# A state-space scan with a mixture-of-experts layer: increment of the state in its own PSUM bank and step, one of two exponentials loaded by DMA, mask folded into the difference product

## The diff under test

- The block of spread cumulated sizes is no longer made per chunk. In the prologue ScalarE takes the exponential of all cumulated sizes once (`e_first`), they go to DRAM (`e_rows`), and DMA broadcasts them over the partitions into LE, half a sequence at a time (`load_e`), after the chunks that read that half. The first chunk of a sequence needs none.
- The `exp` step writes one block: most of the mask is now part of the difference product (rows 15 and up of `csl` and `csr` hold a triangle and the mask), and a product over 14 columns per head adds what is left. ScalarE takes the exponential of 512 columns in place of 1024.
- The freed bank takes the increment of the state (`apart`), in a step `upd` of its own, which can run ahead of `state`. The last sequence keeps the increment in `state`.
- STEPS has a new order. GpSimd fills `csl` and `csr` by copies in place of memsets.

```diff
     PT = 2 * MT
     NP = NM // 2
     WEIGH = 8
+    NSIZE = 3 + 3 * H
 
     u_v = dram["u"].rearrange("s (t p) d -> p (s t) d", p=P)
     out_v = out.rearrange("s (t p) d -> p (s t) d", p=P)
...
         s1 = [le_flat[:, k * TN:(k + 1) * TN] for k in range(12)]
         csp = le_flat[:, 12 * TN:14 * TN].bitcast(bf16)[:, 0:3 * TN].rearrange("p (k n) -> p k n", k=3)
         tri = le_flat[:, 14 * TN:14 * TN + P]
+        e_first = le_flat[:, 15 * TN:16 * TN]
         mask_f = le_flat[:, 16 * TN:16 * TN + P]
         rows_f = le_flat[:, 18 * TN:18 * TN + H * P + P]
...
         dt_cols = tail_bank[:, 0:NT * H]
         cs_cols, tot_cols = bt_bank[:, 0:NT * H], bt_bank[:, NT * H:2 * NT * H]
         turn_bank = [sx_bank, ys_bank]
+        apart = exp_bank[:, 1, 0:INTER]
+
+        def is_last(s):
+            return s == NSEQ - 1
+
         hbuf = [exp_bank[:, k, :] for k in range(2)]
 
         def turned_in(i):
...
+        e_rows = nc.dram_tensor("e_rows", (1, NT * H * P), f32, kind="Internal").ap()
-        names = """started first_consts consts consts_cast zeroed fixed_in rows_out
+        names = """started first_consts consts consts_cast zeroed fixed_in rows_out e_out
-            xdt_done m_done ch_done xw_done sd_done c_done s_ready y_done
+            xdt_done m_done ch_done xw_done sd_done c_done u_done s_ready y_done
+        e_in = [sem(f"e_in{k}") for k in range(2)]
...
         STEPS = [
             ('job', 0),
-            ('chunk', 0), ('conv', 0),
-            ('chunk', 1), ('conv', 1), ('state', 0), ('square', 1), ('exp', 4), ('conv', 2), ('sum', 1),
-            ('chunk', 2), ('outproj', 1), ('ms', 1), ('chain', 1), ('exp', 5), ('job', 1), ('conv', 3), ('exp', 6),
-            ('newton', 1), ('state', 1), ('conv', 4), ('exp', 7), ('apply', 1), ('conv', 5),
-            ('chunk', 3), ('state', 2), ('silu', 0), ('job', 4), ('back', 0), ('state', 3), ('gate', 0), ('job', 2),
-            ('chunk', 4), ('exp', 8), ('x1', 1), ('conv', 6), ('outproj', 0), ('square', 0), ('conv', 7),
-            ('chunk', 5), ('silu', 1), ('sum', 0), ('conv', 8), ('exp', 9), ('state', 4), ('ms', 0), ('chain', 0),
-            ('job', 3),
-            ('chunk', 6), ('conv', 9), ('exp', 10), ('conv', 10), ('logits', 0), ('conv', 11), ('newton', 0),
-            ('state', 5), ('silu', 2),
-            ('chunk', 7), ('apply', 0), ('job', 5), ('x1', 0), ('state', 6), ('silu', 3), ('back', 1), ('exp', 11),
-            ('state', 7), ('logits', 1), ('gate', 1),
+            ('chunk', 0), ('exp', 4), ('conv', 0),
+            ('chunk', 1), ('conv', 1), ('state', 0), ('conv', 2), ('square', 1), ('sum', 1), ('upd', 0),
+            ('outproj', 1), ('exp', 5),
+            ('chunk', 2), ('ms', 1), ('exp', 6), ('chain', 1), ('job', 1), ('conv', 3), ('upd', 1), ('state', 1),
+            ('conv', 4), ('conv', 5), ('exp', 7), ('exp', 8), ('newton', 1),
+            ('chunk', 3), ('silu', 0), ('state', 2), ('upd', 2), ('job', 4), ('state', 3), ('apply', 1), ('gate', 0),
+            ('chunk', 4), ('job', 2), ('upd', 3), ('square', 0), ('x1', 1), ('back', 0), ('conv', 6),
+            ('chunk', 5), ('exp', 9), ('upd', 4), ('sum', 0), ('conv', 7), ('state', 4), ('outproj', 0), ('conv', 8),
+            ('ms', 0), ('chain', 0), ('job', 3),
+            ('chunk', 6), ('exp', 10), ('conv', 9), ('silu', 1), ('conv', 10), ('logits', 0), ('upd', 5), ('exp', 11),
+            ('newton', 0), ('apply', 0), ('state', 5), ('conv', 11),
+            ('chunk', 7), ('silu', 3), ('state', 6), ('upd', 6), ('back', 1), ('job', 5), ('silu', 2), ('state', 7),
+            ('gate', 1), ('logits', 1), ('x1', 0),
         ]
...
             for k in range(3):
                 sp.dma_start(cs_rows[k, :].rearrange("(a r l) -> r a l", a=2, l=P),
                              csp[:, k, :].rearrange("p (a l) -> p a l", a=2)).then_inc(S["rows_out"], 16)
+            sp.wait_ge(S["pre_exp"], 6)
+            sp.dma_start(e_rows[0, :].rearrange("(a r l) -> r a l", a=2, l=P),
+                         e_first.rearrange("p (a l) -> p a l", a=2)).then_inc(S["e_out"], 16)
             sp.wait_ge(S["rows_out"], 48)
+            sp.wait_ge(S["e_out"], 16)
 
             def load_rows(s, half):
...
                     src = cs_rows[k, at:at + HT * H * P].rearrange("(t h l) -> h t l", t=HT, h=H)
                     sp.dma_start(csl[3 + H * k:3 + H * k + H, to, :], src).then_inc(cs_in[half], 16)
 
+            def load_e(s, half):
+
+                HT = TPS // 2
+                lo = 1 - half
+                at = (s * TPS + half * HT + lo) * (H * P)
+                src = e_rows[:, at:at + (HT - lo) * H * P].rearrange("o (t n) -> o t n", n=H * P)
+                sp.dma_start(LE[:, half * HT + lo:(half + 1) * HT, 0, :], src.to_broadcast([P, HT - lo, H * P])
+                             ).then_inc(e_in[half], 16)
+
             load_rows(0, 0)
             load_rows(0, 1)
+            sp.wait_ge(S["p0_tr"], NM)
+            sp.wait_ge(S["consts_cast"], 7)
+            sp.wait_ge(S["fixed_in"], 16 * (TPS + 1))
+            load_e(0, 0)
+            load_e(0, 1)
 
             def emit(s, par, scan, proj, prev, only=None):
                 for what, k in steps(scan, proj, prev, only):
...
                         sp.wait_ge(S["de_done"], s * TPS + (half + 1) * TPS // 2)
                         sp.wait_ge(cs_in[half], (s + 1) * 64)
                         load_rows(s + 1, half)
+                    elif what == "state" and proj and k % (TPS // 2) == TPS // 2 - 1:
+                        half = k // (TPS // 2)
+                        sp.wait_ge(S["c_done"], s * TPS + k + 1)
+                        sp.wait_ge(e_in[half], (s + 1) * 16)
+                        load_e(s + 1, half)
 
             def of_pair(i):
                 return gd[i, :, :]
...
                                          ).then_inc(S["pre_exp"], 1)
                     nc.scalar.activation(tot_all[:, :, :].rearrange("p t h -> p (t h)"), tot_cols, ACT.Exp
                                          ).then_inc(S["pre_exp"], 1)
+                if k == 4:
+                    act.wait_ge(S["pre_dve"], 14)
+                    nc.scalar.activation(e_first, tail_bank[:, 0:TN], ACT.Exp).then_inc(S["pre_exp"], 1)
 
             def emit(s, par, scan, proj, prev, only=None):
                 for what, k in steps(scan, proj, prev, only):
...
                     elif what == "exp":
                         act.wait_ge(S["de_done"], T + 1)
                         wait(act, "c_done", (s - 1) * TPS + k + 1)
-                        nc.scalar.activation(LE[:, k % TPS, :, :], exp_bank[:, :, :], ACT.Exp).then_inc(S["exp_done"], 1)
+                        nc.scalar.activation(LE[:, k % TPS, 1, :], exp_bank[:, 0, :], ACT.Exp).then_inc(S["exp_done"], 1)
                     elif what == "chunk":
                         act.wait_ge(S["bt_done"], T + 1)
                         wait(act, "c_done", T - 1)
...
                 src = first_in(g, n)
                 if j < NPAIR:
                     wait(act, "hg_done", g * NPAIR + j - 1)
+                    if g == 0 and j == 1:
+                        act.wait_ge(S["s_ready"], (NSEQ - 1) * (TPS - 1))
                     nc.scalar.activation(hbuf[j % 2], src[:, :], ACT.Gelu, bias=b1[:, j:j + 1]
                                          ).then_inc(S["gelu_done"], 1)
                 else:
...
             nc.gpsimd.memset(three_halves[:, :], 1.5).then_inc(S["zeroed"], 1)
             nc.gpsimd.memset(w2[:, NPAIR, :], 0.0).then_inc(S["zeroed"], 1)
             nc.gpsimd.memset(hs[:, :, :], 0.0).then_inc(S["zeroed"], 1)
-            nc.gpsimd.memset(csl[:, :, :], 0.0).then_inc(S["zeroed"], 1)
-            nc.gpsimd.memset(csr[:, :, :], 0.0).then_inc(S["zeroed"], 1)
-            nc.gpsimd.memset(first3[:, :], 0.0).then_inc(S["zeroed"], 1)
-            pool.wait_ge(S["zeroed"], 7)
+            pool.wait_ge(S["zeroed"], 4)
 
             def casts():
 
                 pool.wait_ge(S["first_consts"], 96)
                 pool.wait_ge(S["consts"], 16 * len(loads))
+                nc.gpsimd.tensor_copy(maskb[:, :], mask_f).then_inc(S["consts_cast"], 1)
+                nc.gpsimd.tensor_copy(csr[:, :, :].rearrange("p t (h l) -> p (t h) l", h=H),
+                                      mask_f.unsqueeze(1).to_broadcast([P, TPS * H, P])).then_inc(S["consts_cast"], 1)
+                nc.gpsimd.tensor_copy(csl[:, :, :], tri.unsqueeze(1).to_broadcast([P, TPS, P])).then_inc(S["consts_cast"], 1)
                 nc.gpsimd.tensor_copy(fixed[0:3 + 3 * H, :], rows_f[0:3 + 3 * H, :]).then_inc(S["consts_cast"], 1)
-                nc.gpsimd.tensor_copy(first3[0:3, :], rows_f[0:3, H * P:H * P + P]).then_inc(S["consts_cast"], 1)
                 nc.gpsimd.tensor_copy(identb[:, :], ident[:, :]).then_inc(S["consts_cast"], 1)
-                nc.gpsimd.tensor_copy(maskb[:, :], mask_f).then_inc(S["consts_cast"], 1)
                 for c in range(2):
```

(46 more changed lines are left out.)

## The computation

```python
xBC = _silu(_causal_conv1d(xBC, conv_w, conv_b))
dt = jax.nn.softplus(dt + dt_bias)
A_cum = jnp.cumsum(Adt, -1)
L = jnp.exp(_segsum(Adt))                      # exp(cs[l] - cs[s]) for s <= l, else 0
scores = jnp.einsum('bcln,bcsn->bcls', Cc, Bc)
Y_diag = jnp.einsum('bhcls,bcshp->bclhp', scores[:, None] * L, X)
decay_states = jnp.exp(A_cum[..., -1:] - A_cum)
states = jnp.einsum('bcln,bhcl,bclhp->bchpn', Bc, decay_states, X)
...
Y_off = jnp.einsum('bcln,bchpn,bhcl->bclhp', Cc, states, jnp.exp(A_cum))
return (Y_diag + Y_off).reshape(b, s, h, p)
```

## Baseline

| | before |
|---|---|
| median of 3 runs | 620.7 us (618.57 to 620.8) |
| profiled execution | 621.33 us, span 619.1 us |
| granted TensorE clock, mean | 0.947 |
| busy over the span: PE, VectorE, ScalarE, GpSimd | 521.0, 448.0, 385.1, 347.8 us |
| busy from 224 to 276 us (52 us, mid scan): PE, VectorE, ScalarE, GpSimd | 47.26, 40.71, 39.15, 32.20 us |
| granted clock in that stretch, data moved by DMA | 1.00, 18 GB/s |
| loads of 512 KB from `gates`, broadcast to the partitions | 5.7 and 6.5 us to landing |

### One profiled run, no edit

How to read it: one execution, slowest core, us unless ns; L and a number is a source line. 1 busy time by engine, 2 the same in 40 slices (tenths; PEclk the granted TensorE clock), 3 DMA queues, 4 the chain that set the end, 5 groups by cost and what they waited for, 6 DMA issues and landing times.

```text
span 619.1 us, 10825 instructions
## 1 busy us (share of the span) xinstructions
PE 521.0 (84%) x3390; PEld 355.8 (57%) x3390; DVE 448.0 (72%) x1311; ACT 385.1 (62%) x609; POOL 347.8 (56%) x799
## 2 busy tenths in 40 slices
PE   0779357979989889989989989986996899999993
PEld 0558114646656656656656656664774577777773
DVE  5681508769879779779779779778775677777655
ACT  0773546765876876876876876884334565565652
POOL 5852004546656656656656656657866355555443
PEclk9996559989999999999999999997997999999998
DMA  9500000000000000000000000000601667666641
GB/s 249 115 2 7 13 6 2 1 20 3 19 20 3 19 19 4 19 20 3 19 20 3 19 20 3 18 19 3 156 18 40 140 154 173 157 146 146 160 109 51
DMA packets 35971, 32.69 MB, mean 53 GB/s; under 512 B 7131, under 2 KB 25356, under 8 KB 35915
## 3 DMA queue, kind: packets, MB, share of 16 engines
q1 hardware_dynamic: 34667, 31.53, 20.4%
q10 hardware_dynamic: 1248, 0.48, 0.3%
HBM read 23.05 MB, written 4.65 MB: 45 GB/s over the span
## 4 chain that ended last, share of the span: by engine, by line
PE 43%; DVE 25%; POOL 11%; ACT 10%; issue 9%; DMA 2%; SPq 1%; POOLq 0%; DVEq 0%; ACTq 0%
DVE xbc L986 10%; PE proj L1309 8%; PE proj L1363 8%; PE sx_bank L1390 5%; PE ys_bank L1291 4%; PE ys_bank L1390 4%; DVE st L887 3%; DVE LE L974 3%; POOL xn_tile L792 2%; ACT LE L570 2%; DVE Xdt L967 2%; ACT L570 2%; PE ys_bank L1282 1%; PE tail_bank L1247 1%; DVE mv L890 1%
## 5 line engine op out<-in xcount | busy, mean ns | idle before, releaser
L986 DVE SCALAR_TENSOR_TENSOR xbc<-proj,cw,xbc 128x1021 f32<-128x1021 f32 (+2 forms) x90 | 115.0, 1278 | 13.3 <-ACT xbc L581 11.9
L1309 PE MATMUL proj<-xT_all,w_in 128*128 128x512 f32 x180 | 93.5, 644 | 15.8 <-DVE xbc L986 15.2
L773 POOL TENSOR_TENSOR Xw<-Xdt,dec_all 128x256 f32<-128x256 f32 x56 | 34.4, 614 | 125.6 <-DVE Xdt L967 125.6
L570 ACT ACTIVATE LE<-exp_bank 128x1024 f32<-128x1024 f32 x64 | 65.6, 1024 | 23.4 <-PE exp_bank L1262 23.2
L644 ACT ACTIVATE exp_bank<-proj,b 128x512 f32<-128x512 f32 x64 | 42.4, 663 | 48.5 <-PE proj L1363 37.3
L766 POOL TENSOR_TENSOR LE<-LE,xbc 128x512 f32<-128x512 f32 x56 | 71.3, 1273 | 0.0
L1363 PE MATMUL proj<-xT_all,w 128*128 128x512 f32 x128 | 64.0, 599 | 1.8 <-ACT exp_bank L644 1.7
L581 ACT ACTIVATE xbc<-proj,cb,cw 128x1024 f32<-128x1024 f32 x30 | 36.2, 1205 | 39.7 <-PE proj L1309 39.7
L1309 PEld LDWEIGHTS proj<-xT_all,w_in 128*128 128x128 f32 x180 | 32.8, 199 | 45.9 <-issue 24.8
L1291 PE MATMUL ys_bank<-LE,Xdt 128*64 128x128 f32 x512 | 52.6, 290 | 0.3 <-DVE gbuf L1000 0.3
L994 DVE TENSOR_TENSOR St<-ys_bank,Sd 128x256 f32<-128x256 f32 x48 | 20.2, 421 | 42.1 <-PE ys_bank L1291 35.9
(11 more groups left out here) (210 smaller groups left out, 1297.5 us busy)
## 6 DMA issues: line engine op xcount, KB each, us to landing
zs<-gates SPq DMA_DIRECT2D x16, 512.0 KB, 5.7
LE<-gates SPq DMA_DIRECT2D x16, 512.0 KB, 6.5
x_all<-in_u SPq DMA_DIRECT2D x16, 256.0 KB, 5.7
x_all<-on SPq DMA_DIRECT2D x16, 256.0 KB, 2.3
out_dram<-LE SPq DMA_DIRECT2D x15, 256.0 KB, 2.4
csl<-cs_rows SPq DMA_DIRECT2D x48, 4.0 KB
w<-in_W SPq DMA_DIRECT2D x2, 256.0 KB
w_in<-in_in_proj_w ACTq DMA_DIRECT2D x1, 386.0 KB, 4.2
```

What stands on the lines that cost most here:

```text
L570: nc.scalar.activation(LE[:, k % TPS, :, :], exp_bank[:, :, :], ACT.Exp).then_inc(S["exp_done"], 1)
L986: nc.vector.scalar_tensor_tensor(y, seq_cols[pair_of(s, JOBS.index(c))][:, 0:SEQ - late], cw[:, c, i:i + 1], y, ALU.mult, ALU.add).then_in ...
L1309: last = mm(seq_pair[pair_of(s, k)][:, m, :], w_in[:, col:col + P], xT_all[:, at:at + MW], start=True, stop=True)
```

## On the chip

Change in run time: -1.5%.

The changed kernel takes 611.26 us (median of 5 runs, 610.81 to 611.47) against 620.7 us, a ratio of 0.9847 (95% interval 0.9831 to 0.9864), so 9.4 us less. Its profiled execution has a span of 609.4 us, 9.7 us less than the 619.1 us of before, and a mean granted clock of 0.944.

The account below looks back on a forecast made before the run. No engine alone was taken to set the time, TensorE nearest, in a chain of waits across four engines. 620.7 less 21 (woven sequences), 1 (last) and 3 (prologue) gave 596 us; predicted 597 us, range 581 to 613.

Parts of the forecast that it names:

- TensorE's saving counts nearly whole, about 3 us a sequence: Woven sequences: 3.3 us less TensorE work each shortens the path about 3 us, 21 us over seven; VectorE comes next.
- VectorE's addition to the state need no longer wait: Scan: the addition stops waiting for the chunk's output products, which ended most of VectorE's 21.2 us idle in 208 us.
- About 1 us less in the last sequence: Last sequence, after the seven woven ones: the change was to save about 1 us there.
- 3 us less in the prologue: Prologue: four exponentials lose about 1.1 us each, so 4 us, less 1 or 2 for the first load; 3 counted.
- The rival: Scan: new order makes TensorE wait about 4.5 us a sequence for GpSimd's weighting or late broadcasts; 630 us, slower 0.07.

## Afterwards

### Why the prediction was right in its direction and wrong in its size

**What sets the gain.** A woven sequence became 1.67 us shorter, and most of that, about 1 us, comes from the increment of the state now standing behind the chunk's output products in TensorE's order, not from the work that was taken away. Time of one woven sequence at full clock, where 46.34 us is the kernel before and all other cells have the shorter exponential, the loads and the folded mask:

| | increment in the step `state` | own step `upd`, right ahead of `state` | `upd` right behind `state` (order of before) or as changed (new order) |
|---|---|---|---|
| order of before | 46.00 | 45.68 | 45.08 |
| new order | 45.73 | 45.65 | 44.67 |

The removed work gives 0.34 us, the new order then 0.27, and the increment off TensorE's way 1.06: together 1.67. With the order of before, moving only the increment from ahead of `state` to behind it gave 0.60 us; with the new order, moving it back ahead cost 0.98. The whole kernels go the same way: 622.21 us with the order of before and the increment in the state, where falls of the clock ate the 0.34 us, 614.53 with the same order and the increment behind the state, 618.21 with the new order and the increment ahead of the state, 611.26 as changed. In the kernel before, the chain of waits shows why (start us, us, what; Xw is the weighted input of the chunk, of which the increment is made):

```profile
247.20 0.59 POOL LE L766
...
248.39 0.64 POOL Xw L773
249.02 0.14 issue
249.16 0.67 PE ys_bank L1282 x2
249.83 1.02 PE ys_bank L1291 x16
```

GpSimd makes the product with C (L766), then Xw (L773), TensorE the increment from it (L1282), and only then the output products (L1291), which of these two results of GpSimd need the product with C alone. In the changed kernel the chain goes straight from the one to the other:

```profile
239.65 1.24 POOL LE L804
240.89 0.25 issue
241.13 1.09 PE ys_bank L1342 x16
```

**"TensorE's saving counts nearly whole, about 3 us a sequence": wrong, and the step that failed.** TensorE was the busiest engine, at 41.60 of 46.34 us, but in a chain that crosses four engines in a fixed order its busy share didn't say what a microsecond less there is worth. With the order of before and the increment left in the state, 3.2 us less of TensorE and 3.1 us less of ScalarE made a sequence 0.34 us shorter. The first half of a sequence has no exponential in its chain at all. In the second half the chain of before went through two of them (start us, us, what):

```profile
255.49 0.88 ACT LE L570
...
261.30 0.90 ACT LE L570
```

Once they were short, it went past them through VectorE's statistics and taps instead (from the kernel with the order of before and the shorter exponential):

```profile
351.59 1.58 DVE st L924 x8
...
354.84 0.42 DVE Xdt L1012
355.26 0.59 DVE LE L1019
355.86 1.20 DVE xbc L1031
```

From the gain of 0.34 us I infer that this path had been only about 0.3 us shorter. The Trainium skill, Perfetto Trace Analysis, section Identifying the Most-Contended Engine, says to optimize the engine with the highest occupancy first, but to judge TensorE by its weight loads and its share of peak work and not by the busy time of its products. This trace agrees with that reservation: by its weight loads TensorE came behind VectorE (27.63 against 37.94 of 46.34 us), and it was VectorE's path that held the sequence. In the seven woven sequences the forecast was 21 us, and the profile has 12.45.

**"VectorE's addition to the state need no longer wait": true, but read wrong.** Its idle time between 172 and 380 us fell from 21.2 to 0.4 us, but the wait of VectorE's next instruction for the same output products grew from 6.6 to 22.9 us in that window (busy us, mean ns, idle; before, then after):

```profile
L1000 DVE SCALAR_TENSOR_TENSOR gbuf<-xbc,dskip,ys_bank 128x128 f32<-128x128 f32 x72 | 21.5, 340 | 6.6 <-PE ys_bank L1291 6.6
```

```profile
L1046 DVE SCALAR_TENSOR_TENSOR gbuf<-xbc,dskip,ys_bank 128x128 f32<-128x128 f32 x76 | 22.8, 340 | 22.9 <-PE ys_bank L1342 22.9
```

It mostly moved. What counted was that TensorE no longer stood for Xw with ready output products behind it; the prediction named a wait for GpSimd's weighting only as a danger of the new order.

**"About 1 us less in the last sequence": wrong, it lost 4.** From the first to the last chunk the last sequence takes 41.69 us instead of 38.40, though its order is unchanged; the 0.71 us lost behind that chunk stay unexplained. The fall of the clock costs 2.2 us of the 41.69: the granted clock is at 0.50, the lower of its two levels (1.2 of 2.4 GHz), from about 401.5 to 404.9 us and again from about 411.7 to 425.4; with products added where TensorE stands waiting it stayed at 1.00 and the stretch took 39.46 us (the total, 611.09 us, is too uncertain to show it). In the kernel before, the clock was low for about 7 us of its 38.40, and what that cost no run shows, so 2.2 us is the most that the clock can explain of the difference. At least 1.06 us are left, and they begin at the hand-over. The new order ends with silus, so the routing's first exponential has to load its table:

```profile
401.10 1.28 ACT L660 ACT_TABLE_LOAD   x1
...
402.39 0.52 ACT L660 ACTIVATE scored<-logits 128x384 f32<-128x384 f32 x1
```

Before, it followed an exponential and needed none:

```profile
414.82 0.51 ACT L625 ACTIVATE scored<-logits 128x384 f32<-128x384 f32 x1
```

It starts 2.40 us after the first chunk instead of 1.13, and VectorE's and GpSimd's routing steps, which stand ahead of the second chunk's work, are late by 1.0 us from there. The other kernels tell that the end of the new order does this, and not the shorter exponential or the loads: in the three that have these with the order of before, no load stands there, VectorE takes up the routing 1.92 us after the first chunk (1.91 in the kernel before), and the third chunk starts after 7.06 to 7.07 us (8.14 before); in the four with the new order VectorE takes it up after 2.95 to 2.96 us, and in the one of them that kept full clock the third chunk starts after 8.07 us. So up to the third chunk the forecast's 1 us was there with the order of before, and the end of the new order took it back. VectorE's first routing step in the changed kernel, and in one with the order of before whose last sequence starts at 413.55 us:

```profile
402.95 0.36 DVE L1094 TENSOR_SCALAR scored<-scored 128x384 f32<-128x384 f32 x1 [1.24 <-ACT scored L660]
```

```profile
415.47 0.40 DVE L1093 TENSOR_SCALAR scored<-scored 128x384 f32<-128x384 f32 x1
```

That it is the load alone, no run isolated. The Trainium skill, ScalarE: Activation LUTs, section What ACT_TABLE_LOAD costs, gives about 1283 ns for the load, which this trace shows; the drain of about 1380 ns that it adds is not to be seen here, where a load in the prologue starts 0.02 us after the silu ahead of it.

**"3 us less in the prologue": not shown.** The four exponentials and their products did shrink, from 2.58 to 1.34 us each, 5 us in all where 4 were forecast. But the first started 2.52 us later (84.35 instead of 81.83 us), since the exponential over all sizes stands behind two silus with a table load on either side, and the queue fetches the rows after it. The changed kernel came to its first chunk 1.25 us earlier; six further profiled executions with the same prologue got there between 91.28 and 93.75 us, against 92.57 before.

**The rival** of the prediction, a new order that makes TensorE wait about 4.5 us a sequence for GpSimd's weighting or a late broadcast, was the right mechanism with the other sign: the wait for the weighting was in the kernel before, and the new order took it away. No wait for a broadcast shows in the profile of the changed kernel's scan.

### What to carry to other kernels

In a schedule that every engine walks in a fixed order, work removed from the busiest engine pays only as far as the next parallel chain lies behind: look for what the chain of waits would go through instead, as here VectorE's taps, by the gain of 0.34 us only about 0.3 us behind the exponentials. A product that only the next step needs should not stand in the queue ahead of products that are ready sooner; giving it a buffer of its own pays little until its place in the order is changed too (0.3 us with the buffer alone in the order of before, 0.1 in the new one, about 1 us with both). After a reordering, look at the seams: the last sequence, where ScalarE's table at the hand-over and TensorE's clock had changed, lost 3.3 of the 13.7 us gained.

### What the runs showed of the hardware that was not expected

In the same order of the steps, sequences with less work on TensorE can run slower by the clock. With the order of before, the shorter exponential and the increment in `state`, 3 of 5 middle sequences dipped to a mean granted clock of 0.96 and took 47.04 to 47.58 us instead of 46.00; the five of the kernel before, with TensorE busy 41.5 to 41.6 of 46.3 us, all stayed at 1.00. The order counts too: with the increment behind `state` in the order of before, TensorE was busy 38.8 of 45.1 us and one of five fell; in the kernels with the new order it was busy 38.6 to 39.1 of 44.7 to 46.1 us and none did. One such fall (clock 0.57 over 4 us), and ahead of it a stretch in which TensorE was busy 2.65 of 4 us (columns: stretch, its length, then PE, PEld, VectorE, ScalarE and GpSimd busy with their instructions, granted clock, DMA share, GB/s):

```profile
205.95:209.95 4.00, 2.65 (x27) 1.92 (x26) 4.00 (x9) 3.95 (x5) 3.91 (x6) 1.00 0.19 70
209.95:213.95 4.00, 4.00 (x11) 1.83 (x11) 2.86 (x22) 1.47 (x4) 1.23 (x2) 0.57 0.00 0
```

In that place of the four other middle sequences of this kernel TensorE was busy 2.79 to 2.80 of 4 us; two of them kept their clock and two fell, so what decides it stays open. In the last sequence of the changed kernel the clock fell at about 401.5 us without a wait of TensorE longer than 0.8 us just before it.

15 more megabytes of DMA broadcasts over the scan did not make VectorE or GpSimd slower: they were busy 37.65 and 29.91 us per sequence, against 37.94 and 29.93 before. Another transfer did take longer: the 256 KB loads into `x_all` landed after 4.3 us (median) instead of 2.3, and after 2.4 us with the same broadcasts in the order of before.
